# Scatter-add of expert rows: into the output itself, with fewer order waits

### Which function is being tuned?

```python
x = x + _L0_xcond_ref(_layernorm(x), ctx, ctx, tau, delta, Wq, bq, Wk, bk, Wv, bv, Wo, bo)  # (32, 128, 256) f32
x = x + _L0_ffn_ref(_layernorm(x), router_w, w_gate, w_up, w_down)

def _L0_ffn_ref(x, router_w, w_gate, w_up, w_down):
    xt = x.reshape(-1, D)                            # 4096 tokens of 256
    topk_vals, topk_idx = jax.lax.top_k(xt @ router_w.T, 2)
    g = jax.nn.sigmoid(topk_vals)
    g = g / (g.sum(axis=-1, keepdims=True) + 1e-10)
    for e in range(8):
        ge = jnp.sum(jnp.where(topk_idx == e, g, 0), axis=-1)
        h = jax.nn.silu(xt @ w_gate[e]) * (xt @ w_up[e])
        out = out + ge[:, None] * (h @ w_down[e])
```

### What was edited?

The residual X1 is stored straight to the output, the adds go there too, and `sums` and the copy at the end are gone. Padding rows now have token numbers past the end of the output; the indirect DMA has a bounds check that skips them. Before the add of tile t, POOL waits for the add of tile t-2, and for that of tile t-1 only as far as a table says: where the expert changes between t-1 and t the table holds the count with that add done, elsewhere the count of the lap before. DVE makes that table with three small operations, and POOL reads one value of it into a register ahead of each add after the ninth tile.

```diff
-TABLE = 25
+TABLE = 28
-    sums = nc.dram_tensor("sums", (TOK + P, D), F32, kind="Internal").ap()
-    sums_of_batches = sums[0:TOK, :].rearrange("(b l) d -> l b d", l=L)
+    out_of_batches = out.rearrange("b l d -> l b d")
+    out_by_token = out.rearrange("b l d -> (b l) d")
...
-        def copy_out(eng, first, last):
-
-            for i in range(TPI):
-                eng.wait_ge(y_out[i], 16 * NT // TPI)
-            n = TOK // NOUT
-            for c in range(first, last):
-                eng.dma_start(out_rows_of(out)[c * n:(c + 1) * n, :], sums[c * n:(c + 1) * n, :]).then_inc(stored, 16)
-            eng.wait_ge(stored, 16 * NOUT)
...
-            copy_out(sp, 0, NOUT // 2)
+            for i in range(TPI):
+                sp.wait_ge(y_out[i], 16 * NT // TPI)
...
                     pool.wait_ge(y_ready, it * TPI + t + 1)
-                    if inside(it, TPI, t - 1, NT):
+                    if inside(it, TPI, t - 2, NT):
+                        pool.wait_ge(y_out[(t - 2) % TPI], it * 16 + 16 * ((t - 2) // TPI + 1))
+                    if isinstance(it, int) and it * TPI + t == 0:
+                        pool.wait_ge(x1_stored, 16 * NU)
+                        pool.wait_ge(table_step, TABLE)
+                    elif isinstance(it, int) and it * TPI + t <= TPI:
                         pool.wait_ge(y_out[(t - 1) % TPI], it * 16 + 16 * ((t - 1) // TPI + 1))
                     else:
-                        pool.wait_ge(x1_stored, 16 * NU)
+
+                        others = pool.value_load(others_i[0:1, bass.ds(it * TPI + t - 1, 1)], min_val=16,
+                                                 max_val=16 * NT // TPI)
+                        pool.wait_ge(y_out[(t - 1) % TPI], others)
                     pass_waits(pool)
                     pool.indirect_dma_start(
-                        sums[:, :], bass.IndirectOffsetOnAxis(ap=META[:, t % TPI, 1:2].bitcast(U32), axis=0),
-                        YS[:, t % TPI, :], None, compute_op=ALU.add).then_inc(y_out[t % TPI], 16)
+                        out_by_token, bass.IndirectOffsetOnAxis(ap=META[:, t % TPI, 1:2].bitcast(U32), axis=0),
+                        YS[:, t % TPI, :], None, bounds_check=TOK - 1, oob_is_err=False, compute_op=ALU.add
+                        ).then_inc(y_out[t % TPI], 16)
...
             tile_blocks(act, step)
-            copy_out(act, NOUT // 2, NOUT)
...
-                        sp.dma_start(sums_of_batches[:, bass.ds(b, UB), :],
+                        sp.dma_start(out_of_batches[:, bass.ds(b, UB), :],
...
+            const(pool.iota(lap_i[:, :], [[16, NT // TPI], [0, TPI]], base=0, channel_multiplier=0))
...
+            dve.wait_ge(pool_const, 16)
+            dve.tensor_copy(lap_f[:, :], lap_i[:, :]).then_inc(table_step, 1)
+            dve.tensor_tensor(changes[:, 0:NT - 1], te_f[:, 1:NT], te_f[:, 0:NT - 1], ALU.is_gt).then_inc(table_step, 1)
+            dve.wait_ge(table_step, TABLE - 1)
+            dve.scalar_tensor_tensor(out=others_i[:, 0:NT - 1], in0=changes[:, 0:NT - 1], scalar=16.0,
+                                     in1=lap_f[:, 0:NT - 1], op0=ALU.mult, op1=ALU.add).then_inc(table_step, 1)
```

More of the change, by code:

```diff
@@ L195, in build @@
         upto_i = sb("upto_i", [1, NE], I32)
+        lap_i = sb("lap_i", [1, NT], I32)
+        lap_f = sb("lap_f", [1, NT])
+        changes = sb("changes", [1, NT])
+        others_i = sb("others_i", [1, NT], I32)
         tr_i = sb("tr_i", [1, NT], I32)
@@ L287, in build @@
         x1_stored = sem("x1_stored")
-        stored = sem("stored")
         def tile_blocks(eng, step):
@@ L300, in tile_blocks @@
                     step(it, loc)
-        NOUT = 8
-        def copy_out(eng, first, last):
-            for i in range(TPI):
-                eng.wait_ge(y_out[i], 16 * NT // TPI)
-            n = TOK // NOUT
-            for c in range(first, last):
-                eng.dma_start(out_rows_of(out)[c * n:(c + 1) * n, :], sums[c * n:(c + 1) * n, :]).then_inc(stored, 16)
-            eng.wait_ge(stored, 16 * NOUT)
-        def out_rows_of(t):
-            return t.rearrange("b l d -> (b l) d")
         def pad_regions(eng, experts):
```

### What does the profiler show before the change?

One profiled execution on the slowest core, in us unless ns is written; L12 is line 12 of the kernel. 1 busy time (PEld: TensorE's weight loads), 2 busy tenths in 40 slices (PEclk: granted clock), 3 DMA queues, 4 the chain that ended last, 5 costly groups with the idle time before them and its releaser, 6 DMA issues. The chain is left out here.

```text
span 834.2 us, 21200 instructions
## 1 busy us (share of the span) xinstructions
PE 709.2 (85%) x6795; PEld 617.0 (74%) x6796; DVE 409.4 (49%) x959; ACT 334.0 (40%) x648; POOL 350.0 (42%) x531
## 2 busy tenths in 40 slices
PE   4799998997899999987139999999899799999930
PEld 3688887887788887876128888888788688888830
DVE  4456676666556676846414444444443234444410
ACT  2366756555565656645013323323232123223300
POOL 3234566565546556545521324232332234343330
PEclk9899999798987999989559999999999899999985
DMA  4316272543607153440567363636354633333226
GB/s 135 112 31 233 73 264 94 197 160 130 215 27 281 63 198 121 164 142 23 145 188 254 58 197 54 196 56 201 46 134 119 193 50 53 57 54 57 33 32 208
DMA packets 54538, 105.26 MB, mean 126 GB/s; under 512 B 6456, under 2 KB 44608, under 8 KB 50752
## 3 DMA queue, kind: packets, MB, share of 16 engines
q1 hardware_dynamic: 29952, 74.20, 25.3%
q0 software_dynamic: 13440, 17.90, 13.0%
q10 hardware_dynamic: 11072, 12.14, 5.3%
HBM read 57.99 MB, written 50.43 MB: 130 GB/s over the span
## 5 line engine op out<-in xcount | busy, mean ns | idle before, releaser
L370 POOL DMA_INDIRECT sums<-V,META x72 | 112.0, 1555 | 258.2 <-issue 219.1
L494 PE MATMUL PS<-W,XST_high 128*128 x576 | 187.2, 406 | 0.0
L428 DVE TENSOR_TENSOR w_raw<-PS,w_raw 128x512 f32<-128x512 f32 x72 | 49.7, 691 | 172.8 <-ACT w_raw L402 172.8
L494 PEld LDWEIGHTS PS<-W,XST_high 128*128 128x128 f32 x576 | 104.5, 191 | 19.4 <-issue 0.2
L520 PE MATMUL PS<-W,HST_high 128*128 x576 | 112.9, 294 | 6.1 <-DVE V L443 6.1
L494 PE MATMUL PS<-W,XST_low 128*128 x288 | 114.1, 396 | 0.0
L402 ACT ACTIVATE w_raw<-PS 128x512 f32<-128x512 f32 x72 | 43.1, 599 | 173.3 <-PE PS L494 173.3
L1063 ACT ACTIVATE AT<-PS,delta_col 128x1024 f32<-128x1024 f32 x64 | 71.4, 1115 | 71.3 <-PE PS L1205 67.8
L520 PEld LDWEIGHTS PS<-W,HST_high 128*128 128x128 f32 x576 | 89.2, 191 | 7.1 <-issue 7.0
L859 DVE TENSOR_REDUCE NM<-PS 128x8 f32<-128x1024 f32 x64 | 77.9, 1218 | 27.3 <-PE PS L1198 26.6
L1186 PE MATMUL PS<-QB,Kt 32*128 32x256 f32 x512 | 78.6, 427 | 3.8 <-issue 3.8
(11 more groups left out here) (163 smaller groups left out, 1333.1 us busy)
## 6 DMA issues: line engine op xcount, KB each, us to landing
split_weights<-W SPq DMA_DIRECT2D x14, 1536.0 KB
W<-split_weights SPq DMA_DIRECT2D x14, 1536.0 KB, 8.6
XP<-routed_rows ACTq DMA_DIRECT2D x72, 129.0 KB, 2.1
X<-in_x_dram SPq DMA_DIRECT2D x16, 256.0 KB, 3.3
CTX<-in_ctx_dram SPq DMA_DIRECT2D x16, 256.0 KB, 3.2
w_raw<-in_L_ffn_w_gate_dram SPq DMA_DIRECT2D x8, 512.0 KB
w_raw<-in_L_ffn_w_up_dram SPq DMA_DIRECT2D x8, 512.0 KB
w_raw<-in_L_ffn_w_down_dram SPq DMA_DIRECT2D x8, 512.0 KB
```

The lines of the kernel that those rows point to most:

```text
L370: pool.indirect_dma_start(sums[:, :], bass.IndirectOffsetOnAxis(ap=META[:, t % TPI, 1:2].bitcast(U32), axis=0), YS[:, t % TPI, :], None, c ...
L428: dve.tensor_tensor(HS[:, t % 2, :], bank(2 * (t % 2) + 1), SG[:, t % 2, :], ALU.mult).then_inc(h_ready, 1)
L494: ins = pe.matmul(bank(2 * (t % 2) + n), XST[a][:, t % 2, k * P:(k + 1) * P], W[:, bass.ds(w0 + (b * EW + (2 * k + n) * F), F)], start=(k ...
```

### How long did it take before?

| what | value |
|---|---|
| device time, median of 3 runs | 847.6 us (843.71 to 849.58) |
| the profiled execution's own time | 835.98 us |
| its span in the trace | 834.2 us |
| mean granted TensorE clock, share of full speed | 0.918 |
| PE busy | 709.2 us (85%) |
| DVE / ACT / POOL busy | 409.4 / 334.0 / 350.0 us |
| first and last add into `sums` issued at | 445.3 and 814.6 us |

### What did the forecast say?

The prediction took PE to set the expert stage's pace, with POOL's adds behind at the end and the copy on the path. Gains of 16 + 11 + 3 = 30 us took 847.6 to 817.6; it predicted 817.5 us, range 808 to 825.

### What happened to the run time?

The changed kernel takes 806.56 us (median of 4 executions, 805.53 to 813.34) against 845.65 us for the kernel before (median of 4 in the same series, 842.12 to 849.58).

The account below looks back on a forecast made before the run.

Parts of the forecast that it names:

- the median of 847.6 becomes 817.6: Whole kernel: the summed gain of 30 us is taken off the median of 847.6 us, giving 817.6 us.
- The sum of 30 us: Whole kernel: 16 us for the copy, 11 for POOL's lag at the end and 3 for PE's wait.
- In the expert stage PE sets the pace: Expert stage: PE nearly always busy, about 4.8 us a tile; the adds run beside it as a second chain, 4.59 us apart.
- The 3 us counted for PE's wait behind META: Expert stage: late adds delay META and, through DVE, the down product, which waited 6.1 us; 3 us counted as gained.
- The 11 us counted for the lag: End of expert stage: last add issued 12.4 us after the last result is scaled; nearly all goes, say 11 us.
- The 16 us for the copy: End of kernel: the copy, from 818.25 us to the span's end at 834.2, lies on the path; removing it gains 16 us.
- the 3.7 that the prediction left there: End of kernel: the 3.7 us from the last add's issue to the copy's start was to stay.
- The strongest rival: Adds: bounds check and register read cost 0.5 us for each of 72 serial adds, about 868 us; chance of slower 0.03.

### Why was the prediction wrong?

**The measured outcome and its cause.** 806.56 us against 845.65, ratio 0.9554 (0.9483 to 0.9624). Two things were taken from the path that set the end, and each was measured by itself, in a series in which the kernel before took 837.99 us: with the relaxed waits alone the kernel took 819.72 us, 18.3 less; with the copy alone taken away 826.58, 11.4 less (padding rows are skipped in both). The two sum to 29.7, near the 30.4 by which the spans of the two profiled executions differ; what the skipped rows give by themselves is not shown. The larger cause is the chain of adds: 72 indirect DMAs, each issued when the one ahead had landed, took 369.3 us from first to last, and with two allowed under way 349.0.

**The step that failed: "the median of 847.6 becomes 817.6".** The sum of 30 us came out right, though its terms did not, and it was taken from the wrong base. The rows that carry it are of an execution of 836.0 us; 836.0 less 30 is 806.0, and the changed kernel took 806.56. The median of 847.6 stood 11.6 us above the execution whose trace was read, and the prediction neither asked why nor widened its range for it. Two more executions of the same kernel before, at 842.03 and 826.04 us, showed what it can be: 13.6 of the 16.0 us between their spans lie ahead of the first add, in the attention stage, where the change moves the store of the residual and little else; 7.3 of them are there by the first of these stores, with a granted clock of 0.50 against 1.00 from 30 to 40 us. The executions of 842 to 850 us in the first series were not traced, so that they lost their time in the same place is likely and not shown. It also means that a part of the ratio 0.9554 may be a series in which the kernel before was at the upper end of its 826 to 850 us; against the 837.99 of the later series, 806.56 would be a ratio of 0.962, the edge of the interval. The changed kernel itself was not run in that series; an estimate of it there is 819.72, its time with the copy put back, less the 13.1 us of the copy, 806.6.

**"In the expert stage PE sets the pace"**, with the adds as a second chain that only trails it, was wrong for what sets the end. In steady work an add followed the last in about 4.6 us and PE took 4.85 for a tile, so the chain seems to keep up. But at each of the five refills of the weights (issued at 488.0, 527.7, 572.9, 619.6 and 650.7 us) one gap was 10.8 to 11.5 us, some 6.6 more than a plain one, and 0.25 us a tile does not make that up in the 5 to 9 adds from one such gap to the next. Even after the last refill, in 29 tiles, the lag of the add behind its scaling only fell from 16.0 to 12.4 us. The proof is the kernel before with META (each tile's gates and token numbers) copied two tiles earlier: PE's last result was scaled 10.4 us sooner, the last add came at 816.72 us against 814.55, and the time stayed the same, 839.85 us, ratio 0.9980 (0.9925 to 1.0034).

**The 3 us counted for PE's wait behind META** were the mis-sized term: from the first add to the end of the last scaling the changed kernel took 9.3 us less. Taken away alone, that wait had no price of its own. It (6.1 us, 4.9 at once) was a consequence of the late add: META's copy stood behind it in POOL's program, DVE behind META, PE behind DVE. In the changed kernel it is 0.8 us. PE lost more there than it waited: from 650 to 680 us, around the longest of these waits, the granted clock was 0.89 before and 1.00 in the changed kernel. The 11 us counted for the lag were right (12.4 became 1.4), so the two terms, which stood for the length of the chain, gave 20.3 us and not 14. The lag at the end, 12.4 us, showed only how far POOL was behind a PE that the chain itself had held up; once freed, PE finished earlier too.

**The 16 us for the copy** were 13.1 by the traces and 13.2 by the medians, of different series, of the changed kernel and the one with the copy put back. The 16 us from the copy's first issue to the end hold its landing and an end that any kernel has: without a copy 6.5 us pass from the last add to the end, not the 3.7 that the prediction left there. These errors, and 3.0 us by which the attention stage of the profiled execution was later after the change, cancelled: that the sum of 30 came so near the 30.4 between the two spans was in part luck.

**The strongest rival**, dearer adds in a chain that stays serial (868 us), did not come about. POOL's busy time for an add is 1555 ns before and after, and whatever the register read costs at the end lies within the 1.4 us by which the last add follows its result.

**The wait that stays.** In the Trainium skill, "DMA: Bandwidth & Descriptors", section "Two DMAs through the same engine are not ordered", one is told to have the issuing engine wait for the first DMA's semaphore before it issues one that depends on it, since placing both on one queue or engine does not order them. The changed kernel keeps that wait where the expert changes, and no run here leaves it out. The trace shows its price and how little it matters: at the last refill an add was issued at 653.64 us, the next had to wait for its landing and went out at 663.76, and the ones behind that followed after 1.9, 3.6 and 3.8 us.

### What carries over to other kernels?

A serial chain beside the busiest engine sets the end if its step is nearly as long as the engine's and something delays it now and then: compare the two from first to last step (369 against 349 us here), not step by step (4.6 against 4.85). A stall of the busiest engine may be only a consequence of such a chain, and taking it away alone then moves nothing. Take a sum read from a trace off the time of the execution that was traced, and where the median stands elsewhere, say what the difference may be and let the range hold it.

### What did the runs show of the hardware?

- One kernel on one core, unchanged, took 826 to 850 us. Between two traced executions the granted clock in the first microseconds went different ways: 1.00, 0.61 and 0.50 in the longer one from 10 to 40 us, 0.76, 0.73 and 1.00 in the shorter, with PE busy for 6.13 and 5.76, then 6.04 and 5.91 us of the first two of those 10 us stretches. The first store of the residual followed 7.3 us later in the longer one, and over eight traces it came from 62.0 to 70.1 us, in the order of the granted clock from 30 to 40 us.
- With padding rows past the bounds check the least time of an add to landing was 2.7 us, into the output and into a separate buffer alike; without the check it was 3.6 in each of the five traces. In a chain that stays serial the last three gaps were 3.5 to 4.0 us with the check and 4.3 to 4.6 without it. The skipped rows were not tried by themselves.
